# Router columns set beside the first expert pair, that pair moved ahead of the second attention, and a shorter clip mean

### Which function is being tuned?

```python
def _L0_ffn_ref(x, router_w, router_b, expert_w, expert_b):
    scores = jnp.einsum('bsh,eh->bse', x, router_w) + router_b
    probs = jax.nn.softmax(scores, axis=-1)
    top_probs, expert_ids = jax.lax.top_k(probs, K)
    y = jnp.einsum('bsh,edh->bsed', x, expert_w) + expert_b
    out_k = jnp.take_along_axis(y, expert_ids[..., None], axis=2)
    w = top_probs / (jnp.sum(top_probs, axis=-1, keepdims=True) + 1e-09)
    return jnp.einsum('bsk,bskh->bsh', w, out_k)

def _L1_attn_ref(x, Wk, Wq, Wv):
    mean = jnp.mean(x, axis=(-2, -1), keepdims=True)
    var = jnp.mean(jnp.square(x - mean), axis=(-2, -1), keepdims=True)
    xn = (x - mean) * jax.lax.rsqrt(var + EPS)
    ...

h = _L0_tok_ref(x, ...)
h = h + _L0_attn_ref(_layernorm(h), ...)
h = h + _L0_ffn_ref(_layernorm(h), ...)
h = h + _L1_attn_ref(_layernorm(h), ...)
h = h + _L1_ffn_ref(_layernorm(h), ...)
```

### What does the change do?

The router's 8 columns are appended to the experts' weight tile, and the first product of a clip takes 392 columns: the pair of experts 6 and 7 and the router. The pairs come in the order 3, 0, 1, 2. The first pair's products for both halves are issued before the second attention's query/key product; the separate router product is gone. VectorE reads the router's scores in bank_x. On VectorE the low part of y3 now stands before the weighing of the router's choice instead of after it. ScalarE's order is as it was. GpSimd adds the two halves of the clip's variance, so that the mean over the tokens is one matmul instead of two.

```diff
@@ -115,10 +115,8 @@
 
 
 
-        router_f = sb("router_f", [128, 2, EXPERTS])
-        router_h = sb("router_h", [128, 4, EXPERTS], F16)
-        expert_f = sb("expert_f", [128, 2, EXPERTS * C])
-        expert_h = sb("expert_h", [128, 4, EXPERTS * C], F16)
+        expert_f = sb("expert_f", [128, 2, EXPERTS * C + EXPERTS])
+        expert_h = sb("expert_h", [128, 4, EXPERTS * C + EXPERTS], F16)
         w1_f = sb("w1_f", [128, 2, EXPERTS * HID])
         w1_h = sb("w1_h", [128, 4, EXPERTS * HID], F16)
         wv_f = sb("wv_f", [128, 2, C])
@@ -186,6 +184,7 @@
         shift = {k: sb(f"shift{k}", [T, 2]) for k in (0, 2)}
         y2 = sb("y2", [T, 2, C])
         y2_var = sb("y2_var", [T, 2])
+        y2_sum = sb("y2_sum", [T, 1])
         clip_var_eps = sb("clip_var_eps", [128, 1])
         clip_rdev = sb("clip_rdev", [128, 1])
         clip_rdev_v = sb("clip_rdev_v", [128, 1])
@@ -250,7 +249,7 @@
 
         pe_frames, pe_dft, pe_mel, pe_embed = (sem(n) for n in ("pe_frames", "pe_dft", "pe_mel", "pe_embed"))
         pe_y0t, pe_scores_b, pe_mix_b, pe_proj_b = (sem(n) for n in ("pe_y0t", "pe_scores_b", "pe_mix_b", "pe_proj_b"))
-        pe_y1t, pe_router, pe_expert = (sem(n) for n in ("pe_y1t", "pe_router", "pe_expert"))
+        pe_y1t, pe_expert = (sem(n) for n in ("pe_y1t", "pe_expert"))
         pe_clip, pe_y2t, pe_qk, pe_values, pe_scores_d, pe_probs_t, pe_mix_d = (
             sem(n) for n in ("pe_clip", "pe_y2t", "pe_qk", "pe_values", "pe_scores_d", "pe_probs_t", "pe_mix_d"))
         pe_y3t, pe_switch, pe_hot_t, pe_hidden, pe_out = (
@@ -334,7 +333,8 @@
                           (enc_sb[:, :], enc_w), (switch_in[:, :], switch_w),
                           (wq_sb[:, :, :], wq.rearrange("(t p) n -> p t n", t=2)),
                           (wk_sb[:, :, :], wk.rearrange("(t p) n -> p t n", t=2))],
-            "experts": weights(router_f, router_w, KG) + weights(expert_f, expert_w, KG),
+            "experts": (weights(expert_f[:, :, EXPERTS * C:], router_w, KG)
+                        + weights(expert_f[:, :, 0:EXPERTS * C], expert_w, KG)),
             "values": weights(wv_f, wv),
             "switch": weights(w1_f, w1, KM) + [(w2_sb[:, :, :], w2.rearrange("(t p) n -> p t n", t=4)),
                                                (b2_f[:, :], b2)],
@@ -342,13 +342,13 @@
         LOADED = {g: 16 * len(loads) for g, loads in LOADS.items()}
 
 
-        SPLITS = {1: [(router_f, router_h, EXPERT_SCALE, True, "experts"),
-                      (expert_f, expert_h, EXPERT_SCALE, True, "experts")],
+        SPLITS = {1: [(expert_f, expert_h, EXPERT_SCALE, True, "experts")],
                   2: [(wv_f, wv_h, VALUE_SCALE, False, "values"), (qk_f, qk_h, 1.0, False, "attention")],
                   3: [(switch_f, switch_h, 1.0, True, "attention"), (w1_f, w1_h, HIDDEN_SCALE, True, "switch")]}
         OUT_WEIGHTS = 3
 
-        MADE = {"C": 1, "X": 2, "D": 4, "E": 7}
+        ORDER = (3, 0, 1, 2)
+        MADE = {"X": 1, "D": 3, "E": 6}
 
 
         @block.sync
@@ -507,10 +507,14 @@
                     own = own + 1
                     pool.wait_ge(po_own, own)
                     pool.tensor_tensor(y2_var[:, :], y2_var[:, :], rdev[2][:, :],
-                                       ALU.mult).then_inc(po_y2_var, 1)
-
-
-            OWN = {"L": 2, "B": 1, "N": 1, "D": 1, "X": 3}
+                                       ALU.mult).then_inc(po_own, 1)
+                    own = own + 1
+                    pool.wait_ge(po_own, own)
+                    pool.tensor_tensor(y2_sum[:, :], y2_var[:, 0:1], y2_var[:, 1:2],
+                                       ALU.add).then_inc(po_y2_var, 1)
+
+
+            OWN = {"L": 2, "B": 1, "N": 1, "D": 1, "X": 4}
 
             def pool_own_before(j):
                 return before(OWN, j)
@@ -788,8 +792,10 @@
 
                 if g >= 2 or old(x_, 1):
                     pe.wait_ge(ve_combined, 8 * x_ + g - 1)
-                token_major(bank_x[g % 2][0:T, 0:PAIR], y1_s[xp], y1_g[xp], expert_h,
-                            slice(pair * PAIR, (pair + 1) * PAIR), half(t)).then_inc(pe_expert, 1)
+                at = ORDER[pair] * PAIR
+                cols = slice(at, at + PAIR + (EXPERTS if pair == 0 else 0))
+                token_major(bank_x[g % 2][0:T, 0:cols.stop - cols.start], y1_s[xp], y1_g[xp], expert_h,
+                            cols, half(t)).then_inc(pe_expert, 1)
 
             def step(j, par, clip):
                 a, l, b, c, x_, n, d, e, o = (clip(s) for s in "ALBCXNDEO")
@@ -870,6 +876,11 @@
                     pe.wait_ge(ac_power, a + 1)
                     pe.matmul(bank_a[:, 0:TOKENS], mel_sb[0:2 * BINS, :], power[:, :],
                               start=True, stop=True).then_inc(pe_mel, 1)
+                if x_ is not None:
+
+                    pe.wait_ge(ve_y1s, x_ + 1)
+                    experts(x_, xp, 0)
+                    experts(x_, xp, 1)
                 if d is not None:
 
                     if first(j, STAGES["D"]):
@@ -880,25 +891,12 @@
                         last = feature_major(halves(bank_d, 128, TOKENS)[:, m, :], xn_s, None, qk_h,
                                              slice(m * 128, (m + 1) * 128), slice(0, TOKENS))
                     last.then_inc(pe_qk, 1)
-                if c is not None:
-
-                    if first(j, STAGES["C"]):
-
-                        pe.wait_ge(s_split, MADE["C"])
-                    pe.wait_ge(ve_y1s, c + 1)
-                    for t in range(2):
-                        last = token_major(bank_c[0:T, t * EXPERTS:(t + 1) * EXPERTS], y1_s[cp], y1_g[cp],
-                                           router_h, slice(0, EXPERTS), half(t))
-                    last.then_inc(pe_router, 1)
                 if e is not None:
 
                     pe.wait_ge(ve_y3, e + 1)
                     if old(e, 1):
                         pe.wait_ge(ve_out, e)
                     split_transposes(bank_e, y3).then_inc(pe_y3t, 1)
-                if x_ is not None:
-                    experts(x_, xp, 0)
-                    experts(x_, xp, 1)
                 if b is not None:
 
                     pe.wait_ge(ac_probs_b, b + 1)
@@ -962,16 +960,12 @@
                     pe.wait_ge(po_y2_var, n + 1)
                     if a is not None:
                         pe.wait_ge(ac_h0, a + 1)
-                    for t in range(2):
-                        last = pe.matmul(bank_a[:, 0:1], token_mean[:, :], y2_var[:, t:t + 1],
-                                         start=(t == 0), stop=(t == 1))
-                    last.then_inc(pe_clip, 1)
+                    pe.matmul(bank_a[:, 0:1], token_mean[:, :], y2_sum[:, :],
+                              start=True, stop=True).then_inc(pe_clip, 1)
                 if e is not None:
 
 
                     pe.wait_ge(ac_mask, e + 1)
-                    if c is not None:
-                        pe.wait_ge(ve_pick, c + 1)
                     for m in range(2):
                         u = m
                         last = feature_major(halves(bank_c, 128, TOKENS)[:, m, :], y3_s, y3_g, w1_h,
@@ -1074,12 +1068,12 @@
                 for t in range(2):
                     dve.wait_ge(pe_expert, done + t + 1)
                     dve.scalar_tensor_tensor(h2[xp][:, t, :], bank_x[t][0:T, 0:C],
-                                             mix_w[xp][:, t, 2 * pair:2 * pair + 1], so_far[:, t, :],
+                                             mix_w[xp][:, t, 2 * ORDER[pair]:2 * ORDER[pair] + 1], so_far[:, t, :],
                                              ALU.mult, ALU.add).then_inc(ve_pair, 1)
                 for t in range(2):
                     dve.wait_ge(ve_pair, done + t + 1)
                     dve.scalar_tensor_tensor(h2[xp][:, t, :], bank_x[t][0:T, C:2 * C],
-                                             mix_w[xp][:, t, 2 * pair + 1:2 * pair + 2], h2[xp][:, t, :],
+                                             mix_w[xp][:, t, 2 * ORDER[pair] + 1:2 * ORDER[pair] + 2], h2[xp][:, t, :],
                                              ALU.mult, ALU.add).then_inc(ve_combined, 1)
 
             def step(j, par, clip):
@@ -1141,16 +1135,16 @@
                                       ALU.subtract).then_inc(ve_log, 1)
                 if c is not None:
 
-                    dve.wait_ge(pe_router, c + 1)
-                    settled(dve)
-                    for t in range(2):
-                        dve.max(top[:, t, :], bank_c[0:T, t * EXPERTS:(t + 1) * EXPERTS]).then_inc(ve_own, 1)
+                    for t in range(2):
+                        dve.wait_ge(pe_expert, 8 * c + t + 1)
+                        settled(dve)
+                        dve.max(top[:, t, :], bank_x[t][0:T, PAIR:PAIR + EXPERTS]).then_inc(ve_own, 1)
                     dve.wait_ge(ve_own, own + 2)
                     dve.tensor_scalar(neg_top[:, :], top[:, :, 0], -1.0 / EXPERT_SCALE, None,
                                       ALU.mult).then_inc(ve_top, 1)
```

(12 more changed lines are left out.)

### What did one profiled run look like?

The page is one execution under the profiler, slowest core; times in us unless marked ns, Lnnn a source line. Parts: engine busy times, 40 slices in busy tenths (PEclk is TensorE's granted clock), DMA queues, the critical chain, the costliest instruction groups (busy, mean ns, idle before and its releaser), DMA issues.

```text
span 835.3 us, 20818 instructions
## 1 busy us (share of the span) xinstructions
PE 769.1 (92%) x6420; PEld 681.7 (82%) x6420; DVE 705.1 (84%) x2711; ACT 551.9 (66%) x1316; POOL 315.8 (38%) x663
## 2 busy tenths in 40 slices
PE   5397999999999999999999999999999999999865
PEld 3275888888998888888898888888889888888754
DVE  1278899999999999999999999999999999998641
ACT  4346376766777776676676777676677777656653
POOL 2114344334443444334444434433444444433321
PEclk9999899999999999999999999999999999999995
DMA  3200000000000000000000000000000000000000
GB/s 98 71 6 11 1 1 16 15 17 15 15 7 7 14 14 14 14 14 14 14 12 3 13 14 14 14 14 14 14 14 4 10 14 14 9 10 11 11 14 15
DMA packets 19306, 12.86 MB, mean 15 GB/s; under 512 B 9224, under 2 KB 18816, under 8 KB 19274
## 3 DMA queue, kind: packets, MB, share of 16 engines
q1 hardware_dynamic: 19274, 12.47, 5.7%
HBM read 6.32 MB, written 6.14 MB: 15 GB/s over the span
## 4 chain that ended last, share of the span: by engine, by line
PE 46%; DVE 36%; issue 10%; DMA 3%; ACT 3%; DVEq 1%; POOL 1%; SPq 1%; ACTq 0%; POOLq 0%
PE bank_x L752 13%; PE bank_c L759 8%; DVE h L1076 4%; DVE h L1081 3%; DMA expert_f<-in_expert_w 3%; DVE y_s L1044 2%; DVE stats L1050 2%; DVE y L1063 2%; PE bank_b L985 2%; DVE neg_max L1205 2%; PE bank_d L759 2%; DVE qk_tl L1164 2%; PE bank_e L955 2%; DVE h L1295 2%; PE bank_d L993 2%
## 5 line engine op out<-in xcount | busy, mean ns | idle before, releaser
L752 PE MATMUL bank_x<-expert_h,y_s 128*125 128x384 f16 x1024 | 214.3, 332 | 4.2 <-DVE h L1081 4.2
L414 POOL TENSOR_SCALAR var_eps<-moments 125x2 f32<-125x2 f32 x128 | 30.3, 237 | 370.4 <-DVE moments L1057 254.2
L752 PEld LDWEIGHTS bank_x<-expert_h,y_s 128*125 128x125 f16 x1024 | 133.8, 138 | 31.1 <-DVE h L1081 10.1
L1076 DVE SCALAR_TENSOR_TENSOR h<-bank_x,mix_w,h 125x192 f32<-125x192 f32 x256 | 94.2, 408 | 3.0 <-PE bank_x L752 1.4
L418 POOL TENSOR_TENSOR rdev<-var_eps,minus_half 125x2 f32<-125x2 f32 x128 | 91.1, 712 | 10.7
L1081 DVE SCALAR_TENSOR_TENSOR h<-bank_x,mix_w,h 125x192 f32<-125x192 f32 x256 | 93.8, 408 | 0.0
L1050 DVE BATCH_NORM_STATS2 stats<-h 125x6 f32<-125x192 f32 x256 | 79.4, 352 | 6.5 <-ACT h L625 2.1
L752 PE MATMUL bank_x<-expert_h,y_g 97*125 97x384 f16 x256 | 84.9, 332 | 0.0
L759 PE MATMUL bank_c<-y_s,w_h 128*128 128x250 f16 x512 | 74.0, 273 | 4.8 <-ACT units_h L660 3.4
L759 PEld LDWEIGHTS bank_c<-y_s,w_h 128*128 128x128 f16 x512 | 50.3, 103 | 13.5 <-ACT units_h L660 4.3
L625 ACT ACTIVATE h<-bank_a 125x384 f32<-125x384 f32 x32 | 15.7, 490 | 63.4 <-PE bank_a L939 63.4
(11 more groups left out here) (220 smaller groups left out, 2280.9 us busy)
## 6 DMA issues: line engine op xcount, KB each, us to landing
out<-out_sb SPq DMA_DIRECT2D x32, 187.5 KB
frame_sb<-in_x SPq DMA_DIRECT2D x32, 97.7 KB
expert_f<-in_expert_w SPq DMA_DIRECT2D x1, 768.0 KB
expert_f<-in_expert_w SPq DMA_DIRECT2D x1, 582.0 KB
w_sb<-in_w SPq DMA_DIRECT2D x1, 384.0 KB
w_f<-in_w SPq DMA_DIRECT2D x1, 256.0 KB
w_f<-in_w SPq DMA_DIRECT2D x1, 210.0 KB
wv_f<-in_wv SPq DMA_DIRECT2D x1, 192.0 KB, 28.2
```

Source lines behind the costliest of these rows:

```text
L752: last = pe.matmul(out_ap, a_, w_, start=(n == 0), stop=(n == len(five) - 1))
L1076: dve.scalar_tensor_tensor(h2[xp][:, t, :], bank_x[t][0:T, 0:C], mix_w[xp][:, t, 2 * pair:2 * pair + 1], so_far[:, t, :], ALU.mult, ALU.ad ...
```

### How fast was the old version?

| | before |
|---|---|
| time, median of 3 runs | 835.58 us (834.24 to 835.88) |
| profiled execution: time, span of the core | 837.11 us, 835.3 us |
| busy PE (matmul), PEld, DVE, ACT, POOL | 769.1, 681.7, 705.1, 551.9, 315.8 us |
| share of the last chain: PE, DVE, issue | 46%, 36%, 10% |
| granted PE clock, 200 to 700 us | 1.00 |
| router's ten matmuls in the step near 410 us | start 410.97; the next matmul starts 411.65 |
| idle time of DVE, 200 to 700 us, listed by waits | 2.9 us on the router's matmul, 2.6 us on issue |

### What did the forecast say?

The prediction took a chain alternating between VectorE and TensorE to bound the kernel, neither alone. About 1.0 us later in some 29 steps gave +29 us; with about 1 us saved in the fill and part perhaps absorbed, 860 us, range 844 to 868.

### Did it help?

Change in run time: +16.7%.

The changed kernel takes 975.27 us (median of 4 runs, 971.05 to 977.0) against 835.48 us: the ratio is 1.1669, with a 95% interval of 1.1629 to 1.1709. It is slower by 140 us, where 25 were forecast.

What follows compares the result with a forecast made beforehand.

Steps and rivals of the forecast that it cites:

- the direction: Whole kernel: slower, chance 0.81; within 0.2% had 0.04 and faster 0.15.
- the new order alone: Steady steps: first combine, second pair's matmul and one-hot choice about 1.0 us later in some 29 steps, +29 us.
- Neither engine alone sets the period: Steady stretch: the chain changes between VectorE and TensorE once each way per step; neither alone sets the 23.3 us.
- the router's removal is worth little: TensorE: ten router matmuls, 0.68 us per step, go where VectorE sets the pace, so little gain by itself.
- The rival that TensorE alone sets the pace: Steady steps: VectorE's new wait falls into slack, 0.85 us per step goes, near 809 us; faster had chance 0.15.
- The pair ahead of the query/key product holds up ScalarE's copies of y3: ScalarE: qk_th starts about 1.5 us later, near 412.65 instead of 411.17, so y3 is copied near 414.8.
- VectorE's weighing, which used to fill that wait, comes behind it: VectorE: the 1.09 us weighing now follows y3's low part, which starts hardly earlier than its 414.94 of before.
- Part of the delay may be taken up: Steady steps: part of the +29 us delay may be absorbed; no separate size given.
- The fill saves about 1 us of small weight splits: Fill: small weight splits are saved, about 1 us.

### Why the direction was right and the size wrong

The prediction put the loss down to the new order alone: about 1.0 us in each of some 29 steps, 860 us in all. The step that failed is that sum. It had nothing for the place of VectorE's code, which by itself cost 65 of the 140 us, and nothing for the lower clock and the collision that the order brings with it. The direction was not luck: without the code's part the kernel still took 910.2 us, 75 more than before. That is above the top of the range, 868, as well.

The main cause, the largest single part of the 140 us, is where VectorE's code lies: 65 us. The change adds 4 instructions to VectorE's program ahead of the loop and 2 to a pass of the loop (266 records instead of 264), and with that the first of two gaps 256 records apart lies 4 records ahead of a pass's end: the body reaches 4 instructions into a third block. In each pass VectorE then stands still three times with no other engine to wait for: about 0.5 us ahead of the loop's last 4 instructions, 3.3 to 3.6 behind its branch, 0.7 to 0.8 behind its first 6. TensorE waits with it, up to 4.5 us, and then runs at half the clock (granted 0.50 from 416 to 421 us). The queue of instructions carried 72 packets instead of 16, and two of them lie in the long gap. Shifting VectorE's code by 40 one-column memsets ahead of the loop, with the loop untouched, took the changed kernel from 975.4 to 910.2 us, 65 us, and the packets back to 16. Shifting that of the kernel before by 5 did the reverse: 834.9 to 897.9 us and 72 packets. Its gap then lay 3 records ahead of the end of a pass, so by that count the kernel before had room for 2 more instructions. So the traces show the gaps 256 records apart, the long one behind the branch, and packets of instructions in it. Why the two others are shorter no run shows; in the pass shown (468.0 to 468.5 and 473.9 to 474.5 us) they have no packet in them.

The whole is the sum of four parts. The first three were taken away by one edit after the other, the fourth is what stayed:

| taken away | us |
|---|---|
| third block of VectorE's code (shift by 40) | 975.4 to 910.2: 65 |
| low part of y3 ahead of the weighing (put back) | 910.2 to 869.7: 40 |
| normalisation behind GpSimd's subtraction (GpSimd waits) | 869.7 to 851.5: 18 |
| left, against 836.1 us of the kernel before: the pair ahead of the query/key product, the joined router, the clip's mean | 15 |

By the traces, a pass of the loop (two steps, 12 passes) took 57.0, 51.1, 48.6 and 47.2 us in these four kernels, and 46.7 before. The second part is a net one: putting the low part back raised the steps with the collision of the third part from 14 to 28.

Point by point:

- *Neither engine alone sets the period, so the router's removal is worth little.* Right as far as the runs go. With the first three parts taken away, the kernel without the router's own matmuls (0.68 us of TensorE per step) was still 15 us slower than before. The rival that TensorE alone sets the pace, with 809 us, is refuted. What the router's removal is worth by itself was not measured.
- *The pair ahead of the query/key product holds up ScalarE's copies of y3, and VectorE's weighing, which used to fill that wait, comes behind it: about 1.0 us later per step.* The mechanism was right: VectorE's wait of 0.69 us on the y3 copy is in every step, and undoing VectorE's order alone gave back 40 us. Its price was too low, because it was worked out with TensorE's clock and with the overlap with GpSimd as they had been. In the changed kernel with 40 memsets ahead of the loop (910.2 us, no code gaps) TensorE waits 1.4 us for the combine before the next experts' matmuls, and in every second step these then run at a lowered clock (granted 0.62 from 478.5 to 483 us, 1.00 from 455.5 to 460 us; 0.97 from 250 to 700 us, 1.00 before). The chain of that kernel in two steps that follow each other, the second slow:

```profile
455.86 0.82 PE bank_x L757 x5
...
478.68 1.34 PE bank_x L757 x5
480.02 1.60 PE bank_d L757 x10
481.62 0.43 PE bank_e L954 x2
482.05 1.17 PE bank_x L757 x5
```

  The five matmuls of one pair and one half take 0.82 us in the first step, 1.34 and 1.17 in the second, and the product that makes the second attention's values takes 1.60 instead of about 1.1. A pass takes 51.1 us there, 4.4 more than the 46.7 of before. By the rows some 1.4 of it is the lowered clock (0.52 and 0.35 on the two pairs, 0.53 on the values' product), 0.84 one collision with GpSimd, and the rest, about 2.2, is 1.1 us per step: near the delay of 1.0 that was forecast. That split is an estimate from the rows; no run has the clock's part by itself.
- *Part of the delay may be taken up.* The reverse: it was made larger. The sum, which held the new order alone, lacked a term for VectorE's code (65 us), one for the lowered clock behind TensorE's waits (about 1.4 us per pass by the rows above), and one for the changed phase between VectorE and GpSimd (18 us).
- *The fill saves about 1 us of small weight splits.* No run shows that saving. In the kernel with the first three parts taken away, VectorE's first one-hot choice (`best`) starts at 121.66 us instead of 114.06, 7.6 us later, and the granted clock from 45 to 115 us is 0.88 instead of 0.95. That is about half of the 15 us that are left; the 12 passes at 47.2 instead of 46.7 us are most of the rest.
- *The collision.* Before, VectorE's second normalising operation started just ahead of GpSimd's subtraction (426.42 against 426.56 us) and took 0.37 us. With the new phase GpSimd starts 0.03 us earlier than it, and it takes 1.20 us, in 28 steps of the kernel with 40 memsets ahead and y3's low part put back; making GpSimd wait for VectorE's normalisation, with nothing else changed, took 869.7 to 851.5 us. In both kernels the operation that starts second is the one that gets longer: VectorE's here (1.20 instead of 0.37 us), in the kernel before GpSimd's (1.23 instead of 1.14 us). What holds the second one up, and for how long, the rows do not settle: in the kernel before the two overlapped by 0.23 us, and GpSimd's became only 0.09 us longer.

What stays open: how the last 15 us divide between the moved pair, the joined router columns and the clip's mean, since no run undid one of these alone, and what makes the fill longer. And the code's cost in the changed kernel was shown by moving it, not by making it shorter.

### What carries over to other kernels?

An edit that adds a few instructions to a loop on one engine can cost more than the work it moves (here 6 instructions more cost 65 us by where they put the loop). When a gap stands behind a loop's branch, with no engine to wait for ("issue"), count the records between the gaps and look at the queue of instructions before arguing about the order; shifting the code by some cheap instructions ahead of the loop told it here in one run (975.4 to 910.2 us). Where engines run in step without slack, a reordering should be priced with the waits that it makes on TensorE, because here the clock fell behind them (five matmuls took 1.34 instead of 0.82 us), and with the operations of other engines that it moves on top of each other (1.20 instead of 0.37 us here).

### What was not expected of the hardware?

- Three gaps in a pass of VectorE's loop with no engine to wait for, 0.5, 3.3 to 3.6 and 0.7 to 0.8 us in the changed kernel, with packets of instructions in the long one. With the lower clock behind them (granted 0.50 and 0.66 in the two windows of 5 us), the shifts put their cost at 63 to 66 us for 12 passes, 5.3 to 5.5 us each.
- Five one-column memsets at the head of VectorE's program made the kernel before 7.4% slower, by their place alone.
- 0.03 us in the starts of two operations on VectorE and GpSimd decided whether VectorE's took 0.37 or 1.20 us, and with it 18 us of the whole.
